# Two slots instead of four for the buffer of stored gates, in a fused feed-forward, attention, feed-forward kernel

## The chip, the cores and the metric

The kernel runs on 1 core of one Trainium2 chip. The metric is device time in microseconds (us) of one execution, as the median of the runs. The engines are TensorE (PE in the profile, its weight loads PEld), VectorE (DVE), ScalarE (ACT), GpSimd (POOL) and SyncE (SP), which here issues all transfers (SPq).

## The reference

The input x is [32, 512, 256] float32: 16,384 tokens, 32 sequences of 512. Three residual layers follow one another:

```
x = x + 0.5 * ffn(layernorm(x))
x = x + attention(layernorm(x))
x = x + 0.5 * ffn(layernorm(x))          # same weights as the first

ffn: mask_logits = (xf @ m1) @ m2 + mb            # per token 16 groups of 64
     quant_mask  = argmax of each group           # one unit of 64 is kept in each group
     res = relu(xf . w1[:, j, quant_mask]) . w2[quant_mask, j, :] + b2

attention (4 heads of 64, 64 slots):
     q = swish(x@Wq); k = swish(x@Wk); v = x@Wv
     f = log_sigmoid(x@Wf) / 8;  s = 1 - exp(f)
     a recurrence over the tokens of a sequence, states decayed by exp(f),
     then a softmax over the slots, a norm per head and @ Wo
```

## The kernel before

The tokens are cut into 128 tiles of 128 rows. The kernel has three phases: the first feed-forward (which also computes the projections of the attention for each tile), the attention, and the second feed-forward. x between phases, the projections (`projected`) and the gates (`gates_d`) go through memory outside the core.

Each engine has its own instruction stream, written out as a `Phase`: a list of pairs (stage, offset). In step s an engine runs its stages in the order of the list, each for tile s + offset. The phase loops over steps (unrolled by 4 in the first), the ends are written out, and the end of one phase is interleaved with the start of the next. Engines meet only through semaphores. `after(eng, sem, t, lag)` makes an engine wait until tile t - lag has passed a stage, `after_dma` until a transfer of tile t - lag in that slot has landed, with one semaphore per slot. `t.slot` is the tile number modulo 2, `t.ring` modulo 4.

In step s of the first phase these stages matter, each engine's in this order:

- SyncE: `norm.load` (s+6), `load_residual` (s), `store` (s-2), `norm.move_blocks` (s+4, four transfers, L287, waits for VectorE's `turn_blocks` of that tile), `norm2.move_blocks` (s-3, four transfers), `store_projected` (s-6, L531), `store_gates` (s-8, L535).
- GpSimd: `add_bias` (s-1, L570), `norm.low` (s+3, L298), `norm.centre` (s+5), `norm2.low` (s-4), `norm2.centre` (s-2), `gate_low` (s-7, L577).
- ScalarE: `norm.high` (s+3, L293), `norm2.high` (s-4, L293), `mid_high` (s, L592, evicts the hidden layer, waits for TensorE's `pick`), `scale_vf` (s-5, L632), `low_high` (s+2, L598 and L599), `swish` (s-5, L605, between two table loads), `gate_softplus` (s-5, L611 to L618), `gate_high` (s-6, L624 and L625, writes `gates_out`).
- VectorE: `finish` (s-2, L689), `gate_logsig` (s-6, L703), statistics (L250), `norm2.turn_blocks` (s-3, L281), L258, `norm.turn_blocks` (s+4, L281), `mid_low` (s, L674, waits for `mid_high`), `low_low` (s+2), `first_max` (s+1, L653), `reached` (s+1, L658), `reject` (s+1, L667).
- TensorE: `up` (s), `pick` (s), `project_vf` (s-5), `low_rank` (s+2), `mask_logits` (s+1), `project_qk` (s-5, waits for `scale_vf`), `down` (s-1, waits for `mid_low`).

`gates_out` holds, per tile, exp of the gate and its logarithm as two float16 halves (L624, L625 on ScalarE, L577 on GpSimd). `store_gates` writes it to `gates_d`, 256 KB a tile. The attention phase reads it back into other buffers.

Of the kernel before, what the change touches and what calls it, by code (L numbers as in the profile page):

```python
# [21 lines left out]
P = 128  # L22
# [32 lines left out]
def after_dma(eng, sems, tile, lag=0):  # L55

    if tile.has(lag):
        eng.wait_ge(sems[tile.slot], tile.half * 16 + 16 * (1 - lag // 2))


def after_ring_dma(eng, sems, tile, lag=0):

    if tile.has(lag):
        back, ring = divmod(tile.ring - lag, 4)
        eng.wait_ge(sems[ring], tile.quarter * 16 + 16 * (1 + back))
# [49 lines left out]
def build(nc, a, out, tiles, d_model, d_ff, d2, d_low, heads):  # L115
# [29 lines left out]
    with ctx:  # L145
        def sb(name, shape, dt=f32):
            return ctx.enter_context(nc.sbuf_tensor(name, shape, dt))
# [7 lines left out]
        def four(name):  # L155
            return [sem(f"{name}{r}") for r in range(4)]
# [38 lines left out]
        absgate = sb("absgate", [P, 2, d_model])  # L195
        lnone = sb("lnone", [P, 2, d_model])
        logsig = sb("logsig", [P, 2, d_model])
        gates_out = sb("gates_out", [P, 4, 2, d_model])
        att_x_res = sb("att_x_res", [P, 2, d_model])
        att_x_out = sb("att_x_out", [P, 2, d_model])  # L200

# [302 lines left out]
        def ffn_phase(src, dst, base, starts_at, low_ps, res_ps, projected=None):  # L504
# [13 lines left out]
            def on_sync(sp):  # L518
                def load_residual(t):

                    after(sp, out_made, t, lag=2)
                    sp.dma_start(x_res[:, t.slot], src_t[t.row]).then_inc(res_loaded[t.slot], 16)

                def store(t):
                    after(sp, out_made, t)
                    sp.dma_start(dst_t[t.row], x_out[:, t.slot]).then_inc(out_stored[t.slot], 16)

                def store_projected(t):
                    after(sp, vf_scaled, t)
                    after(sp, swish_made, t)  # L530
                    sp.dma_start(projected[t.row], qkvf_out[:, t.slot, 0:3]).then_inc(qkvf_stored[t.slot], 16)  # L531

                def store_gates(t):
                    after(sp, S["gate_low"], t)
                    sp.dma_start(gates_by_tile[t.row], gates_out[:, t.ring]).then_inc(gates_stored[t.ring], 16)  # L535

                def begin():
                    if in_first:
                        load_low_rank_in(sp)
                    else:  # L540
                        for s in range(2):
                            sp.wait_ge(att_stored[s], 16 * 16)

                def finish_stores():
                    if in_first:
                        for r in range(4):
                            sp.wait_ge(gates_stored[r], 16 * tiles // 4)
                    for s in range(2):
                        if in_first:
                            sp.wait_ge(qkvf_stored[s], 16 * tiles // 2)  # L550
                        sp.wait_ge(out_stored[s], 16 * (base + tiles) // 2)

                if in_first:
                    stages = [(lambda t: norm.load(sp, t, src_t), 6), (first_only(load_up, sp), 5),
                              (load_residual, 0), (store, -2),
                              (lambda t: norm.move_blocks(sp, t), 4), (first_only(load_down, sp), 3),
                              (first_only(load_attention, sp), 2), (lambda t: norm2.move_blocks(sp, t), -3),
                              (store_projected, -6),
                              (store_gates, -8)]
                else:  # L560
                    stages = [(lambda t: norm.load(sp, t, src_t), 6), (load_residual, 0), (store, -2),
                              (lambda t: norm.move_blocks(sp, t), 4)]
                return Phase(stages, tiles, base, UNROLL, LONGEST_LAG, starts_at, begin, finish_stores)

            def on_gpsimd(pool):
                def add_bias(t):
                    if is_first(t):
                        pool.wait_ge(highs_made, 5)
                    after_dma(pool, res_loaded, t)
                    nc.gpsimd.tensor_tensor(x_res[:, t.slot], x_res[:, t.slot], half_b2[:, :],  # L570
                                            ALU.add).then_inc(res_biased, 1)

                stages = [(add_bias, -1), (lambda t: norm.low(pool, t), 3), (lambda t: norm.centre(pool, t), 5)]
                def gate_low(t):
                    after(pool, S["gate_high"], t)
                    high_low = halves_of(gates_out[:, t.ring])
                    nc.gpsimd.tensor_tensor(high_low[:, 1], logsig[:, t.slot], high_low[:, 0], ALU.subtract  # L577
                                            ).then_inc(S["gate_low"], 1)

                if in_first:  # L580
                    stages += [(lambda t: norm2.low(pool, t), -4), (lambda t: norm2.centre(pool, t), -2), (gate_low, -7),
                               (first_only(make_attention_consts, pool), 0)]
                    return Phase(stages, tiles, base, UNROLL, LONGEST_LAG, starts_at,
                                 lambda: make_ffn_consts(pool))
                return Phase(stages, tiles, base, UNROLL, LONGEST_LAG, starts_at)

            def on_scalar(act):
# [32 lines left out]

                def gate_high(t):
                    after(act, S["gate_logsig"], t)
                    after_ring_dma(act, gates_stored, t, lag=4)
                    nc.scalar.activation(gates_out[:, t.ring, 1], logsig[:, t.slot], ACT.Exp, scale=GATE)  # L624
                    nc.scalar.activation(halves_of(gates_out[:, t.ring])[:, 0], logsig[:, t.slot], ACT.Copy  # L625
                                         ).then_inc(S["gate_high"], 1)

                def scale_vf(t):
# [207 lines left out]
        def attention_phase(src, projected, dst, starts_at):  # L836
# [78 lines left out]
            def on_sync(sp):  # L915
                def load_gates(t):
                    after(sp, S["St_made"], t, lag=4)
                    sp.dma_start(gates[:, t.ring], gates_by_tile[t.row]).then_inc(gates_loaded[t.ring], 16)

                def load_mixed(t):  # L920

                    if t.chunk:
                        after_chunk(sp, S["decay_col_done"], t, LATER, lag=4)
                        sp.dma_start(mixed[:, t.ring], mixed_rows[t.row - 1, :, 0:1]
                                     ).then_inc(mixed_loaded[t.ring], 16)

                def load_qkv(t):

                    after(sp, S["o_done"], t, lag=4)
                    sp.dma_start(qkv[:, t.ring], projected[t.row]).then_inc(qkv_loaded[t.ring], 16)  # L930

                def load_residual(t):
                    after(sp, S["att_res_added"], t, lag=2)
                    sp.dma_start(x_res[:, t.slot], src_t[t.row]).then_inc(res_loaded[t.slot], 16)  # L934

                def store(t):
                    after(sp, S["att_res_added"], t)
                    sp.dma_start(dst_t[t.row], x_out[:, t.slot]).then_inc(att_stored[t.slot], 16)  # L938

                def move_o(t):  # L940
                    after(sp, S["o_turned"], t)
                    for b in range(P // BLOCK):
                        rows = slice(b * BLOCK, (b + 1) * BLOCK)
                        sp.dma_start(oT_32[:, t.slot, :, rows], o_blocks[rows, t.slot]).then_inc(o_moved[t.slot], 16)  # L944

                def begin():
                    for r in range(4):
                        sp.wait_ge(gates_stored[r], 16 * 8)
                    for s in range(2):
                        sp.wait_ge(qkvf_stored[s], 16 * 16)  # L950
                        sp.wait_ge(out_stored[s], 16 * 16)

                def finish_stores():
                    for s in range(2):
                        sp.wait_ge(att_stored[s], 16 * tiles // 2)

                return Phase([(load_residual, -4), (load_qkv, 2), (load_gates, 4), (load_mixed, 4), (store, -5),
                              (move_o, -3)],
                             tiles, base, UNROLL, LONGEST_LAG, starts_at, begin, finish_stores)
# [361 lines left out]
        qk_projected, vf_projected = sem("qk_projected"), sem("vf_projected")  # L1321
        swish_made, vf_scaled = sem("swish_made"), sem("vf_scaled")
        qkvf_stored, qkvf_ps = pair("qkvf_stored"), bank(7)
        gates_stored = four("gates_stored")

        def halves_of(gates):
            return gates[:, 0].bitcast(f16).rearrange("p (n d) -> p n d", n=2)
# [86 lines left out]
```

## Time and profile before

| | |
|---|---|
| time, median of 3 runs | 3092.07 us (3091.74 to 3093.93) |
| profiled execution: time | 3092.07 us |
| profiled execution: span from first to last instruction | 3090.2 us |
| busy share of the span: PE, DVE, POOL, ACT | 96%, 86%, 63%, 56% |
| instructions | 99842 |
| moved by transfers | 387.13 MB, mean 125 GB/s |

The first phase runs from the start to about 1270 us, the attention to about 2200 us, the second feed-forward from there to the end. The busy shares are means over these phases, which have different limits. Matmuls are pipelined and their ends are modelled, so a busy TensorE is not one at its peak. Idle time of an engine that does not set the pace costs nothing.

### The profile page before, as it was taken

To read this page: it belongs to the slowest core of one execution; us is meant where nothing else is said; L and a number is where in the kernel's file an instruction comes from. 1 tells how busy PE (TensorE), PEld (TensorE's weight loads), DVE (VectorE), ACT (ScalarE), POOL (GpSimd) and SP (SyncE) were. 2 spreads that over 40 slices of the span, in tenths; PEclk is the share of its full clock that TensorE was granted. 3 is DMA by queue.
4 is the path that set the end of the run, shared out by engine and by line. 5 is a ranking of instruction groups with operands and counts; after the bars stand their busy time and mean duration, and the time that the engine had idled before them with its cause. 6 is when DMAs were issued, how large, how long until landed. Compare 5 with 4: busy or idle time off the path is not lost. (4 is left out here: it accounts for less than half of the span.)

```text
span 3090.2 us, 99842 instructions
## 1 busy us (share of the span) xinstructions
PE 2957.7 (96%) x34112; PEld 2584.9 (84%) x34112; DVE 2653.7 (86%) x4369; ACT 1719.6 (56%) x4296; POOL 1962.3 (63%) x3063
## 2 busy tenths in 40 slices
PE   3999999999999999889999999999899999999999
PEld 2788888888888888678888888888688888888888
DVE  5899998899999999467777788877799999999998
ACT  2687777777777777755555555555222222222222
POOL 4788888888888887345555555555555555555553
PEclk8999999999999999999999999999999999999999
DMA  3455555555555555546666666666333333333332
GB/s 91 95 140 140 138 139 138 136 136 136 136 136 136 136 137 137 157 141 169 171 167 174 167 175 166 176 168 165 86 78 77 78 75 75 75 75 75 75 77 60
DMA packets 796454, 387.13 MB, mean 125 GB/s; under 512 B 584661, under 2 KB 730453, under 8 KB 796377
## 3 DMA queue, kind: packets, MB, share of 16 engines
q1 hardware_dynamic: 796376, 386.13, 47.7%
q8 instruction: 46, 0.75, 0.1%
q14 instruction: 32, 0.25, 0.0%
HBM read 184.55 MB, written 134.22 MB: 103 GB/s over the span
## 5 line engine op out<-in xcount | busy, mean ns | idle before, releaser
L759 PE MATMUL banks<-ffn_xT_hl,w_hl 128*128 128x128 f16 x12288 | 730.4, 219 | 0.0
L493 PE MATMUL banks<-w_hl,midT_hl 128*128 128x256 f16 x6144 | 715.9, 273 | 6.0 <-DVE low_hl L680 5.4
L759 PEld LDWEIGHTS banks<-ffn_xT_hl,w_hl 128*128 128x128 f16 x12288 | 705.0, 98 | 4.0 <-issue 0.5
L493 PEld LDWEIGHTS banks<-w_hl,midT_hl 128*128 128x128 f16 x6144 | 597.0, 98 | 76.7 <-DVE midT_hl L674 7.2
L653 DVE TENSOR_TENSOR_SCAN runmax<-restart,banks 128x1024 f32<-128x1024 f32 x256 | 585.4, 2287 | 8.1 <-PE banks L739 0.2
L592 ACT ACTIVATE midT_hl<-banks 128x1024 f16<-128x1024 f32 x256 | 261.9, 1023 | 297.3 <-PE banks L771 297.3
L674 DVE SCALAR_TENSOR_TENSOR midT_hl<-banks,midT_hl 128x1024 f16<-128x1024 f32 x256 | 312.0, 1219 | 95.6 <-ACT midT_hl L592 95.5
L298 POOL TENSOR_TENSOR ffn_xT_hl<-ffn_xT,ffn_xT_hl 128x256 f16<-128x256 f32 x256 | 187.7, 733 | 300.5 <-ACT ffn_xT_hl L293 298.0
L658 DVE TENSOR_TENSOR step<-runmax 128x1024 bf16<-128x1024 f32 x256 | 338.7, 1323 | 8.9
L493 PE MATMUL banks<-wqkfv_hl,att_xT_hl 128*128 128x512 f16 (+1 forms) x1536 | 293.3, 327 | 0.6 <-ACT qkvf_out L605 0.6
L570 POOL TENSOR_TENSOR x_res<-x_res,half_b 128x256 f32<-128x256 f32 x256 | 271.5, 1060 | 17.1 <-DMA x_res<-x 16.9
L1033 ACT ACTIVATE prob<-logit,minus_top 128x64 f32<-128x64 f32 x512 | 172.1, 337 | 162.8 <-DVE minus_top L1097 162.8
L598 ACT ACTIVATE low_hl<-banks 128x128 f16<-128x128 f32 x256 | 70.2, 274 | 338.8 <-PE banks L493 338.8
L262 POOL TENSOR_TENSOR ffn_var_eps<-ffn_moments,eps_col 128x1 f32<-128x1 f32 x256 | 50.0, 195 | 299.5 <-DVE ffn_moments L258 299.5
L293 ACT ACTIVATE ffn_xT_hl<-ffn_xT 128x256 f16<-128x256 f32 x256 | 104.8, 409 | 235.0 <-DMA ffn_xT<-ffn_blocks 235.0
L667 DVE TENSOR_TENSOR unpicked<-step 128x1024 bf16<-128x1024 bf16 x256 | 219.6, 858 | 6.9
L266 POOL TENSOR_TENSOR ffn_rstd<-ffn_var_eps,minus_half 128x1 f32<-128x1 f32 x256 | 193.7, 756 | 20.1
L737 PE MATMUL banks<-m_high,low_hl 128*128 128x512 f16 x512 | 196.0, 383 | 7.8 <-issue 5.5
L1082 DVE TENSOR_TENSOR masked<-banks,causal 128x1024 f32<-128x1024 f32 (+1 forms) x130 | 157.1, 1208 | 48.9 <-PE banks L1197 48.9
L493 PEld LDWEIGHTS banks<-wqkfv_hl,att_xT_hl 128*128 128x128 f16 x1536 | 140.2, 98 | 67.9 <-issue 1.9
L739 PE MATMUL banks<-m_low_mb,low_h 128*128 128x512 f16 x512 | 196.1, 383 | 0.0
L274 POOL TENSOR_TENSOR ffn_xn<-ffn_xc,ffn_rstd 128x256 f32<-128x256 f32 x256 | 159.5, 623 | 34.0
(137 smaller groups left out, 6531.1 us busy)
## 6 DMA issues: line engine op xcount, KB each, us to landing
projected<-qkvf_out SPq DMA_DIRECT2D x128, 384.0 KB, 2.4
qkv<-projected SPq DMA_DIRECT2D x128, 384.0 KB, 3.4
ffn_xT<-ffn_blocks SPq DMA_DIRECT2D x1024, 32.0 KB, 2.0
gates_d<-gates_out SPq DMA_DIRECT2D x128, 256.0 KB, 2.8
gates<-gates_d SPq DMA_DIRECT2D x128, 256.0 KB, 3.5
x_in<-in_L_attn_x SPq DMA_DIRECT2D x128, 128.0 KB, 2.6
x_res<-in_L_attn_x SPq DMA_DIRECT2D x128, 128.0 KB, 2.3
x<-x_out SPq DMA_DIRECT2D x128, 128.0 KB, 2.2
```

The lines of the kernel that those rows point to most:

```text
L266: nc.gpsimd.tensor_tensor(self.rstd[:, t.slot], self.var_eps[:, t.slot], minus_half[:, 0:1], ALU.pow).then_inc(self.rstd_made, 1)
L298: nc.gpsimd.tensor_tensor(self.xT_hl[:, t.ring, 1], self.xT[:, t.slot], self.xT_hl[:, t.ring, 0], ALU.subtract).then_inc(self.low_made, 1)
L493: last = nc.tensor.matmul(dst, left(lp, k), right(rp, k), start=(k == 0 and lp == rp), stop=(k == blocks - 1 and lp == 1))
L570: nc.gpsimd.tensor_tensor(x_res[:, t.slot], x_res[:, t.slot], half_b2[:, :], ALU.add).then_inc(res_biased, 1)
L592: nc.scalar.activation(midT_hl[:, t.slot, 0], mid_ps[t.slot], ACT.Relu).then_inc(mid_high_made, 1)
L653: nc.vector.tensor_tensor_scan(runmax[:, :], restart[:, :], logits_ps[:, :], FLOOR, ALU.add, ALU.max).then_inc(runmax_made, 1)
L658: nc.vector.tensor_tensor(step[:, :, 1:d2 + 1], groups, groups[:, :, d2 - 1:d2].broadcast_to([P, GROUPS, d2]), ALU.is_equal).then_inc(step ...
L667: nc.vector.tensor_tensor(unpicked[:, t.slot].rearrange("p (g d) -> p g d", g=GROUPS), step[:, :, 0:d2], step[:, :, 1:d2 + 1], ALU.is_ge). ...
L674: nc.vector.scalar_tensor_tensor(midT_hl[:, t.slot, 1], mid_ps[t.slot], 0.0, midT_hl[:, t.slot, 0], ALU.max, ALU.subtract).then_inc(mid_lo ...
L737: nc.tensor.matmul(logits_ps[:, cols], low_hl[:, t.slot], m2_high2[:, cols], start=True, stop=False)
L739: last = nc.tensor.matmul(logits_ps[:, cols], low_h1[:, t.slot], m2_low_mb[:, cols], start=False, stop=True)
L759: nc.tensor.matmul(mid_ps[t.slot][:, cols], w1_hl[:, wp, k, cols], xT_hl[:, t.ring, xp, k], start=(c % PER_BANK == 0 and k == 0 and wp == xp),
```

## The change

`gates_out` has two slots (by `t.slot`) where it had four (by `t.ring`), and two semaphores `gates_stored` instead of four. ScalarE's `gate_high` waits for the store of the tile two before its own, where it waited for the one four before. SyncE's two collective waits for these stores, at the end of the first phase and at the start of the attention, count on two semaphores instead of four.

```
-        gates_out = sb("gates_out", [P, 4, 2, d_model])
+        gates_out = sb("gates_out", [P, 2, 2, d_model])
...
                 def store_gates(t):
                     after(sp, S["gate_low"], t)
-                    sp.dma_start(gates_by_tile[t.row], gates_out[:, t.ring]).then_inc(gates_stored[t.ring], 16)
+                    sp.dma_start(gates_by_tile[t.row], gates_out[:, t.slot]).then_inc(gates_stored[t.slot], 16)
...
                 def finish_stores():
-                    if in_first:
-                        for r in range(4):
-                            sp.wait_ge(gates_stored[r], 16 * tiles // 4)
                     for s in range(2):
                         if in_first:
                             sp.wait_ge(qkvf_stored[s], 16 * tiles // 2)
+                            sp.wait_ge(gates_stored[s], 16 * tiles // 2)
                         sp.wait_ge(out_stored[s], 16 * (base + tiles) // 2)
...
                 def gate_low(t):
                     after(pool, S["gate_high"], t)
-                    high_low = halves_of(gates_out[:, t.ring])
+                    high_low = halves_of(gates_out[:, t.slot])
...
                 def gate_high(t):
                     after(act, S["gate_logsig"], t)
-                    after_ring_dma(act, gates_stored, t, lag=4)
-                    nc.scalar.activation(gates_out[:, t.ring, 1], logsig[:, t.slot], ACT.Exp, scale=GATE)
-                    nc.scalar.activation(halves_of(gates_out[:, t.ring])[:, 0], logsig[:, t.slot], ACT.Copy
+                    after_dma(act, gates_stored, t, lag=2)
+                    nc.scalar.activation(gates_out[:, t.slot, 1], logsig[:, t.slot], ACT.Exp, scale=GATE)
+                    nc.scalar.activation(halves_of(gates_out[:, t.slot])[:, 0], logsig[:, t.slot], ACT.Copy
                                          ).then_inc(S["gate_high"], 1)
...
                 def begin():
-                    for r in range(4):
-                        sp.wait_ge(gates_stored[r], 16 * 8)
                     for s in range(2):
                         sp.wait_ge(qkvf_stored[s], 16 * 16)
+                        sp.wait_ge(gates_stored[s], 16 * 16)
                         sp.wait_ge(out_stored[s], 16 * 16)
...
-        gates_stored = four("gates_stored")
+        gates_stored = pair("gates_stored")
```

## Rows read from the trace of the kernel before

**Rows 1.** Busy time by stretch: stretch, its length, engines busy (instructions), clock, transfers.

```profile
100.00:600.00 500.00, 500.00 (x5952) 419.88 (x5951) 451.14 (x680) 396.60 (x731) 403.34 (x627) 1.00 0.51 135
```

**Rows 2.** Instructions of `midT_hl` on ScalarE, 160 to 1180 us.

```profile
L592 ACT ACTIVATE midT_hl<-banks x106: 1024/1024/1025, 167.0 to 1171.2; 128x1024 f16<-128x1024 f32 x106
```

**Rows 3.** Waits, 160 to 1180 us: total us, times, longest.

```profile
ACT midT_hl L592 <- PE banks L771: 136.4, 105, 1.4
DVE midT_hl L674 <- ACT midT_hl L592: 67.6, 104, 0.8
...
SPq L287 <- DVE ffn_blocks L281: 111.7, 104, 1.2
```

**Rows 4.** SyncE's queue in order of time: start, length in us.

```profile
607.40 2.60 SPq L287 DMA_DIRECT2D ffn_xT<-ffn_blocks  x4
610.04 2.58 SPq L287 DMA_DIRECT2D att_xT<-att_blocks  x4
...
613.49 0.34 SPq L535 DMA_DIRECT2D gates_d<-gates_out  x1
```

**Rows 5.** ScalarE in order of time.

```profile
604.25 0.40 ACT L624 ACTIVATE gates_out<-logsig 128x256 f32<-128x256 f32 x1
...
605.17 0.40 ACT L293 ACTIVATE att_xT_hl<-att_xT 128x256 f16<-128x256 f32 x1
606.87 1.02 ACT L592 ACTIVATE midT_hl<-banks 128x1024 f16<-128x1024 f32 x1 [1.29 <-PE banks L771]
608.16 0.60 ACT L632 ACTIVATE qkvf_out<-banks 128x512 f32<-128x512 f32 x1 [0.27 <-PE banks L493]
...
613.82 0.40 ACT L624 ACTIVATE gates_out<-logsig 128x256 f32<-128x256 f32 x1
...
616.43 1.02 ACT L592 ACTIVATE midT_hl<-banks 128x1024 f16<-128x1024 f32 x1 [1.29 <-PE banks L771]
```

**Rows 6.** Issue to landing of the stores of `gates_out`, 160 to 1180 us.

```profile
DMA to landing us min/median/max: 2.5/2.7/3.3
```

**Rows 7.** VectorE in order of time.

```profile
598.36 1.23 DVE L674 SCALAR_TENSOR_TENSOR midT_hl<-banks,midT_hl 128x1024 f16<-128x1024 f32 x1 [0.73 <-ACT midT_hl L592]
...
602.26 1.64 DVE L658 TENSOR_TENSOR step<-runmax 128x1024 bf16<-128x1024 f32 x1
...
606.96 0.41 DVE L281 STREAM_TRANSPOSE ffn_blocks<-ffn_xn 128x256 f32<-128x256 f32 x1
607.92 1.22 DVE L674 SCALAR_TENSOR_TENSOR midT_hl<-banks,midT_hl 128x1024 f16<-128x1024 f32 x1 [0.55 <-ACT midT_hl L592]
...
611.83 1.23 DVE L658 TENSOR_TENSOR step<-runmax 128x1024 bf16<-128x1024 f32 x1
...
616.26 0.41 DVE L281 STREAM_TRANSPOSE ffn_blocks<-ffn_xn 128x256 f32<-128x256 f32 x1
```

**Rows 8.** TensorE in order of time: the start of `project_qk`.

```profile
618.72 0.83 PE L493 MATMUL banks<-att_xT_hl,wqkfv_hl 128*128 128x128 f16 x12
```

**Rows 9.** ScalarE and SyncE in order of time, at the first store of `gates_out`.

```profile
135.57 0.40 ACT L624 ACTIVATE gates_out<-logsig 128x256 f32<-128x256 f32 x1
...
135.73 0.43 SPq L535 DMA_DIRECT2D gates_d<-gates_out  x1
```

**Rows 10.** SyncE and ScalarE in order of time, where the attention begins.

```profile
1277.80 0.43 SPq L535 DMA_DIRECT2D gates_d<-gates_out  x1
...
1279.34 0.40 ACT L624 ACTIVATE gates_out<-logsig 128x256 f32<-128x256 f32 x1
```

**Rows 11.** GpSimd in order of time: `gate_low` twice.

```profile
602.14 0.67 POOL L577 TENSOR_TENSOR gates_out<-logsig,gates_out 128x256 f16<-128x256 f32 x1
...
611.88 1.70 POOL L577 TENSOR_TENSOR gates_out<-logsig,gates_out 128x256 f16<-128x256 f32 x1
```

**Rows 12.** VectorE in order of time, a late step.

```profile
1201.03 1.22 DVE L674 SCALAR_TENSOR_TENSOR midT_hl<-banks,midT_hl 128x1024 f16<-128x1024 f32 x1 [0.71 <-ACT midT_hl L592]
...
1210.13 0.41 DVE L281 STREAM_TRANSPOSE ffn_blocks<-ffn_xn 128x256 f32<-128x256 f32 x1
```

More of the change, by code:

```diff
@@ L197, in build @@
         logsig = sb("logsig", [P, 2, d_model])
-        gates_out = sb("gates_out", [P, 4, 2, d_model])
+        gates_out = sb("gates_out", [P, 2, 2, d_model])
         att_x_res = sb("att_x_res", [P, 2, d_model])
@@ L534, in store_gates @@
                     after(sp, S["gate_low"], t)
-                    sp.dma_start(gates_by_tile[t.row], gates_out[:, t.ring]).then_inc(gates_stored[t.ring], 16)
+                    sp.dma_start(gates_by_tile[t.row], gates_out[:, t.slot]).then_inc(gates_stored[t.slot], 16)
                 def begin():
@@ L544, in finish_stores @@
                 def finish_stores():
-                    if in_first:
-                        for r in range(4):
-                            sp.wait_ge(gates_stored[r], 16 * tiles // 4)
                     for s in range(2):
@@ L550, in finish_stores @@
                             sp.wait_ge(qkvf_stored[s], 16 * tiles // 2)
+                            sp.wait_ge(gates_stored[s], 16 * tiles // 2)
                         sp.wait_ge(out_stored[s], 16 * (base + tiles) // 2)
@@ L575, in gate_low @@
                     after(pool, S["gate_high"], t)
-                    high_low = halves_of(gates_out[:, t.ring])
+                    high_low = halves_of(gates_out[:, t.slot])
                     nc.gpsimd.tensor_tensor(high_low[:, 1], logsig[:, t.slot], high_low[:, 0], ALU.subtract
@@ L622, in gate_high @@
                     after(act, S["gate_logsig"], t)
-                    after_ring_dma(act, gates_stored, t, lag=4)
-                    nc.scalar.activation(gates_out[:, t.ring, 1], logsig[:, t.slot], ACT.Exp, scale=GATE)
-                    nc.scalar.activation(halves_of(gates_out[:, t.ring])[:, 0], logsig[:, t.slot], ACT.Copy
+                    after_dma(act, gates_stored, t, lag=2)
+                    nc.scalar.activation(gates_out[:, t.slot, 1], logsig[:, t.slot], ACT.Exp, scale=GATE)
+                    nc.scalar.activation(halves_of(gates_out[:, t.slot])[:, 0], logsig[:, t.slot], ACT.Copy
                                          ).then_inc(S["gate_high"], 1)
@@ L946, in begin @@
                 def begin():
-                    for r in range(4):
-                        sp.wait_ge(gates_stored[r], 16 * 8)
                     for s in range(2):
                         sp.wait_ge(qkvf_stored[s], 16 * 16)
+                        sp.wait_ge(gates_stored[s], 16 * 16)
                         sp.wait_ge(out_stored[s], 16 * 16)
@@ L1323, in build @@
         qkvf_stored, qkvf_ps = pair("qkvf_stored"), bank(7)
-        gates_stored = four("gates_stored")
+        gates_stored = pair("gates_stored")
         def halves_of(gates):
```

## Prediction

> **What bounds the kernel now.** I read the page first, then the busy time by stretch, then the waits of the first feed-forward phase, and last the order of time on each engine around 600 us, where nothing of the start is left. The busy time by stretch shows TensorE busy for all of a 500 us stretch at full clock [rows 1], so in this phase TensorE sets the pace. A step (one tile) takes (1171.2 - 167.0) / 105 = 9.564 us, from the first and last start of the 106 evictions of line 592 [rows 2]. The others follow closely: the waits [rows 3] show ScalarE held up 105 times by TensorE before that eviction (136.4 us, 1.3 us a step), VectorE 104 times by ScalarE (67.6 us, 0.65 us a step), and SyncE's queue 104 times by VectorE's `ffn_blocks` (111.7 us, 1.1 us a step). So ScalarE, VectorE and SyncE have about one microsecond of room in a step, no more. That room is what the change must fit into.
>
> **The change part by part.** No arithmetic, transfer or engine assignment changes. Both versions issue the same 128 stores and 256 writes of `gates_out`. What changes is when a slot of `gates_out` may be written again: ScalarE's `gate_high` of tile t waits for the store of tile t-2 instead of t-4.
>
> Which two instructions meet? In step s ScalarE ends with `gate_high` of tile s-6. SyncE's step s ends with `store_gates` of tile s-8. These are exactly two tiles apart, so the new wait is for the store of the same step. In time: SyncE issues it at 613.49 [rows 4] and ScalarE's `gate_high` of the same step starts at 613.82 [rows 5]. (That both belong to one step follows from SyncE's L287 at 607.40, which moves the blocks that VectorE turned in that step, and from the eviction at 606.87.) A store lands 2.5 to 3.3 us after its issue, median 2.7 [rows 6]. With 0.03 us for the semaphore to be seen (VectorE's turn ends 606.96 + 0.41 = 607.37, SyncE issues at 607.40 [rows 4, 7]) `gate_high` could start at 613.49 + 2.73 = 616.22, not 613.82: 2.4 us late. With four slots the store waited for had been issued two steps earlier, which is why that wait appears nowhere.
>
> Behind the waiting instruction on ScalarE are the second half of `gate_high`, the two L293 copies of the next step and then `mid_high`, the eviction of line 592. From `gate_high` to the second L293 is 605.17 - 604.25 = 0.92 us, and one more pitch of 0.31 (0.92 / 3) gives 1.23 us. So `mid_high` starts at 616.22 + 1.23 = 617.45 instead of 616.43 [rows 5], 1.0 us late after its room of 1.3 us is used up. VectorE's L674 waits for it, and TensorE's `project_qk` waits for `scale_vf` behind it: 617.45 + 1.29 + 0.60 = 619.34, against a start at 618.72 before [rows 8]. TensorE thus loses about 0.6 us at the first occurrence.
>
> The question is what happens over many steps, and here the wait closes a ring:
> - VectorE ends `turn_blocks` at step s. SyncE was waiting for it, then issues eight block moves and two stores back to back. From 607.37 to the gates store at 613.49 is 6.12 us [rows 4, 7].
> - Store lands and is seen: 2.73 us [rows 6].
> - ScalarE from `gate_high` to the `mid_high` of step s+1: 1.23 us. From there to VectorE's `mid_low`: 607.92 - 606.87 = 1.05 us [rows 5, 7].
> - VectorE from `mid_low` of step s+1 to the end of `turn_blocks` of step s+2, all in order and almost without a gap: 607.92 to 616.26 + 0.41 = 8.75 us, or 598.36 to 607.37 = 9.01 us [rows 7]. The two lengths alternate. The longer one has an L658 of 1.64 instead of 1.23 us. Two such rings run interleaved (even and odd steps) on engines that work in order, so the slower sets the pace: I take 9.01.
>
> The sum is 6.12 + 2.73 + 1.23 + 1.05 + 9.01 = 20.14 us for two steps, 10.07 us a step. Before, two steps take 19.13 us. So a step becomes 0.506 us longer, and TensorE now waits that long in each. The first wait is that of tile 2, where the store of tile 0 is issued at 135.73 and `gate_high` starts at 135.57 [rows 9], so it binds at once, at step 8. The last step with a `turn_blocks` of this phase is 123, as stage offset 4 of 128 tiles gives. 123 - 8 = 115 steps x 0.506 = 58.2 us.
>
> At the end of the phase SyncE no longer moves `ffn` blocks and issues the store earlier. Only where the attention phase's loads begin it is close again: a store at 1277.80 lands 1280.5, and the `gate_high` of its step starts at 1279.34 [rows 10], 1.2 us late. I add 1 us (0 to 5, since SyncE's queue there is irregular). Attention and the second feed-forward phase do not touch `gates_out`. The waits at the start of attention and at the end ask for the same stores (32 tiles, 128 tiles), two waits instead of four, hidden behind the other waits there: 0. The 4 KB per partition and the two semaphores saved cost and give nothing that a row shows: 0.
>
> Against the profiled execution (3092.07 us, of which 3090.2 are the span; it is also the median of the three runs): 3092.1 + 58.2 + 1 = 3151 us.
>
> **Bounds of the unknown terms.** VectorE's stretch is the least certain, because its two-input operations and GpSimd's lengthen each other: L658 takes 1.23 or 1.64 us, GpSimd's L577 0.67 or 1.70 [rows 7, 11]. ScalarE's copies reach GpSimd later than now (measured from `turn_blocks`, some 1.6 us), so the overlaps will shift. Shortest: 8.75, with a landing of 2.5: ring 19.68, 9.84 a step, +32 us, 3124. Longest: 9.51 us, the stretch from 1201.03 to 1210.13 + 0.41 [rows 12], with a landing of 2.8: ring 20.74, 10.37 a step, +93 us, 3185. I stay at 9.01, which is in the middle of the phase's ordinary pattern.
>
> The page SBUF — State Buffer of the Trainium skill ("SBUF: two separate sides") says that VectorE and GpSimd take a shared port pair as an exclusive lock, and that whoever starts first makes the other wait. These rows agree: the 1.64 us L658 started at 602.26 with L577 in flight until 602.81, and the 1.70 us L577 started just after an L658. By this rule the shift would put a 0.67 us GpSimd operation ahead of L658 or not, which moves the sum by up to 0.3 us a step, inside the bounds above.
>
> **Rivals.**
> - *The store is hidden anyway, no change (3092).* Place: ScalarE's idle 1.3 us before L592 takes up the wait. It decides at a ring of 19.13 us, 1.0 us less than mine. For it: the wait of 2.4 us is nominally off TensorE, and half of it does fit. Against: even the shortest ring of rows is 19.68. The page Trainium Kernel Development and Optimization of the Trainium skill ("Best Practices") advises double-buffering for overlapping transfers with compute, which would let one expect two slots to be enough. Here the transfer of the same step is the one waited for, so two slots overlap it with only part of a step.
> - *Short ring (about 3108).* VectorE and GpSimd get out of each other's way as the step grows: an estimated stretch 0.3 us below 8.75 with a 2.5 us landing gives 9.69 a step, +15 us. For it: there is more slack for both. Against: the shorter of the two lengths that alternate [rows 7] is 8.75.
> - *TensorE pays its first stall in every step (3168).* 0.62-0.66 us x 115 = 71 to 76 us. For it: that is what one step alone shows. Against: SyncE's and VectorE's next events move with it, over two steps.
> - *Contention decides (3210).* One more GpSimd operation of 0.67 us falls ahead of VectorE's two-input operations in every ring: 9.51 + 0.67, ring 21.34, 10.67 a step, +127 us. Against: GpSimd has room for its own work, and each overlap costs one of the two only.
>
> **How the numbers follow.** The ring with lengths between the bounds: 0.78. Short ring: 0.08. No change: 0.03. TensorE's stall in every step: 0.05 (it ends inside the range). Contention: 0.06. The range goes from 3120 (a little under the short bound, as every term was measured with less queueing or more) to 3187 (the long bound with the transition's few us): it leaves out 0.17. About 0.2% (6 us) is what a measurement can tell from no change. Slower 0.96, same 0.02, faster 0.02: a gain would need an effect of the memory layout that no row shows.
>
> **What the changed kernel's profile would show.** A step of 10.0 to 10.1 us between the starts of L592. ScalarE idle before L624, 10.07 - 1.23 - (6.95 - 0.27) = 2.2 us each or somewhat more, 126 times, some 270 to 310 us, put down to the store `gates_d`. No wait of L592 for TensorE any more. TensorE idle about 0.5 us a step, before `project_qk`, for `qkvf_out` L632. VectorE idle about 1.1 us before L674 instead of 0.65. The other phases unchanged in length. I would be wrong if the store landed sooner, if it were issued before `turn_blocks`, or if VectorE's stretch left 8.75 to 9.5 us.

## The result, and the profile after

The changed kernel takes 3169.75 us (median of 4 runs, 3163.51 to 3170.76), the kernel before 3092.66 us in the same comparison: a ratio of 1.0245, 95% interval 1.0227 to 1.0263, 77 us slower. The profiled execution took 3169.87 us with a span of 3168.1. In `after` the code of the first phase stands two or three lines higher: L624 is now L622, L592 is L590, L674 is L672, L703 is L701, L577 is L575.

First the waits between 160 and 1180 us, as in [rows 3]: who waited for what, us in total, times, longest.

```profile
ACT gates_out L622 <- DMA gates_d<-gates_out: 240.8, 99, 3.5
POOL ffn_xT_hl L298 <- ACT ffn_xT_hl L293: 181.0, 99, 2.9
DVE midT_hl L672 <- ACT midT_hl L590: 105.1, 63, 2.1
PEld banks L493 <- ACT qkvf_out L630: 81.3, 54, 1.9
PE banks L493 <- ACT qkvf_out L630: 56.1, 53, 1.4
```

The first line did not exist before: in 99 steps of the window `gate_high` waits for a store of `gates_out`. The eviction of the hidden layer no longer waits for TensorE (136.4 us in [rows 3], no line here), and TensorE now waits for ScalarE's `scale_vf` in about every second step. SyncE's queue of the same window:

```profile
SPq L287 <- DVE ffn_blocks L281: 116.5, 100, 1.3
SPq L522 <- DVE x_out L687: 81.9, 52, 2.0
```

It still waits for VectorE's `turn_blocks` in every step, which is the other half of the ring. In every second step it also waits, before that, for VectorE's `finish` (28.5 us in 52 waits before). This second wait ends before the one for `turn_blocks` and so costs nothing here, but it comes back in c1 below.

The evictions of the same window, and TensorE's busy time in the stretch of [rows 1] (second column PE):

```profile
L590 ACT ACTIVATE midT_hl<-banks x99: 999/1002/1005, 169.5 to 1169.2; 128x1024 f16<-128x1024 f32 x99
```

```profile
100.00:600.00 500.00, 474.61 (x5599) 392.72 (x5598) 431.38 (x639) 368.20 (x688) 381.12 (x587) 1.00 0.48 127
```

(1169.2 - 169.5) / 98 = 10.20 us a step, against 9.564 from [rows 2]. TensorE is idle for 25.4 of 500 us, 0.52 us a step, at the same full clock, so the clock has no part in it. The other 0.12 of the 0.64 us a step does not show as idle time: TensorE's records are busy for 474.6 us in 49.0 steps, 9.68 us a step against 9.56. Why was not followed.

Then ScalarE and VectorE of the changed kernel in order of time (start, length in us; the wait in brackets):

```profile
607.47 0.42 ACT L622 ACTIVATE gates_out<-logsig 128x256 f32<-128x256 f32 x1 [3.19 <-DMA gates_d<-gates_out]
...
608.72 1.00 ACT L590 ACTIVATE midT_hl<-banks 128x1024 f16<-128x1024 f32 x1
...
616.48 0.42 ACT L622 ACTIVATE gates_out<-logsig 128x256 f32<-128x256 f32 x1 [1.41 <-DMA gates_d<-gates_out]
...
617.72 1.00 ACT L590 ACTIVATE midT_hl<-banks 128x1024 f16<-128x1024 f32 x1
...
627.99 0.42 ACT L622 ACTIVATE gates_out<-logsig 128x256 f32<-128x256 f32 x1 [3.40 <-DMA gates_d<-gates_out]
...
629.24 1.00 ACT L590 ACTIVATE midT_hl<-banks 128x1024 f16<-128x1024 f32 x1
```

```profile
609.75 1.23 DVE L672 SCALAR_TENSOR_TENSOR midT_hl<-banks,midT_hl 128x1024 f16<-128x1024 f32 x1 [1.98 <-ACT midT_hl L590]
...
618.57 0.41 DVE L281 STREAM_TRANSPOSE ffn_blocks<-ffn_xn 128x256 f32<-128x256 f32 x1
618.91 1.19 DVE L672 SCALAR_TENSOR_TENSOR midT_hl<-banks,midT_hl 128x1024 f16<-128x1024 f32 x1
...
627.77 0.41 DVE L281 STREAM_TRANSPOSE ffn_blocks<-ffn_xn 128x256 f32<-128x256 f32 x1
630.27 1.23 DVE L672 SCALAR_TENSOR_TENSOR midT_hl<-banks,midT_hl 128x1024 f16<-128x1024 f32 x1 [2.08 <-ACT midT_hl L590]
```

The steps are not equal. The evictions start 9.00 and then 11.52 us apart, and the wait is short in one step and long in the next. These are the two interleaved rings of the even and the odd steps. In one of them VectorE waits 2.0 us for the eviction in each round (609.75, 630.27), so every link of that ring is tight. The other trails it as closely as VectorE allows: at 618.91 VectorE comes too late to wait, which is a little slack in that ring. Over two steps both take the same time.

The ring in numbers, as means of both rings between 160 and 1180 us, each from the starts of the instructions named. They are good to some 0.03 us, as the last line shows:

| us | before | after |
|---|---|---|
| end of `turn_blocks` to issue of the gates store | 6.17 | 6.16 |
| issue to `gate_high` | not linked | 2.79 |
| `gate_high` to `mid_high` | 2.63, of which 1.29 waiting | 1.25 |
| `mid_high` to `mid_low` | 1.06 | 1.07 |
| `mid_low` to end of `turn_blocks` (VectorE's stretch) | 8.91 | 9.16 |
| sum, and two steps | - , 19.13 | 20.43, 20.40 |

That the intervals add up to two steps is no proof in itself, since they follow one another. What they show is that the room of before (the wait of 1.29 us) is gone from the ring. Whether each interval really costs half of its length per step is what the experiments test.

The span grew by 77.9 us. The first phase took 74.0 of it: L592 started from 51.1 to 1266.5 us before, L590 from 50.8 to 1340.2 after. ScalarE's first `expG` (an exponential that only the attention phase computes) comes 76.1 us later than before (1362.5 against 1286.4), its last 77.6 us later.

### The profile page after: what moved, and what is told of

It reads as the page before. It is cut to its first block and busy times, and to the rows that moved or that the text cites. A ratio compares the mean times of both kernels' runs of the same rounds, so it can differ in the third digit from the quotient of the medians.

```text
span 3168.1 us, 99842 instructions
## 1 busy us (share of the span) xinstructions
PE 2972.7 (94%) x34112; PEld 2583.9 (82%) x34112; DVE 2672.8 (84%) x4369; ACT 1712.7 (54%) x4296; POOL 1975.6 (62%) x3063
## 5 line engine op out<-in xcount | busy, mean ns | idle before, releaser
L298 POOL TENSOR_TENSOR ffn_xT_hl<-ffn_xT,ffn_xT_hl 128x256 f16<-128x256 f32 x256 | 178.0, 695 | 455.1 <-ACT ffn_xT_hl L293 455.1
L672 DVE SCALAR_TENSOR_TENSOR midT_hl<-banks,midT_hl 128x1024 f16<-128x1024 f32 x256 | 311.3, 1216 | 146.0 <-ACT midT_hl L590 143.9
L656 DVE TENSOR_TENSOR step<-runmax 128x1024 bf16<-128x1024 f32 x256 | 344.8, 1347 | 8.9
L590 ACT ACTIVATE midT_hl<-banks 128x1024 f16<-128x1024 f32 x256 | 259.6, 1014 | 148.1 <-PE banks L769 147.8
L568 POOL TENSOR_TENSOR x_res<-x_res,half_b 128x256 f32<-128x256 f32 x256 | 232.0, 906 | 17.1 <-DMA x_res<-x 16.9
L293 ACT ACTIVATE ffn_xT_hl<-ffn_xT 128x256 f16<-128x256 f32 x256 | 105.1, 410 | 228.8 <-DMA ffn_xT<-ffn_blocks 228.8
L622 ACT ACTIVATE gates_out<-logsig 128x256 f32<-128x256 f32 x128 | 53.4, 417 | 284.9 <-DMA gates_d<-gates_out 282.6
L1079 DVE TENSOR_TENSOR masked<-banks,causal 128x1024 f32<-128x1024 f32 (+1 forms) x130 | 157.1, 1208 | 52.3 <-PE banks L1194 52.2
L493 PEld LDWEIGHTS banks<-att_xT_hl,wqkfv_hl 128*128 128x128 f16 x1536 | 91.2, 98 | 121.7 <-ACT qkvf_out L630 108.4
```

The costliest lines, as they stand in the source:

```text
L298: nc.gpsimd.tensor_tensor(self.xT_hl[:, t.ring, 1], self.xT[:, t.slot], self.xT_hl[:, t.ring, 0], ALU.subtract).then_inc(self.low_made, 1)
L493: last = nc.tensor.matmul(dst, left(lp, k), right(rp, k), start=(k == 0 and lp == rp), stop=(k == blocks - 1 and lp == 1))
L590: nc.scalar.activation(midT_hl[:, t.slot, 0], mid_ps[t.slot], ACT.Relu).then_inc(mid_high_made, 1)
L656: nc.vector.tensor_tensor(step[:, :, 1:d2 + 1], groups, groups[:, :, d2 - 1:d2].broadcast_to([P, GROUPS, d2]), ALU.is_equal).then_inc(step ...
L672: nc.vector.scalar_tensor_tensor(midT_hl[:, t.slot, 1], mid_ps[t.slot], 0.0, midT_hl[:, t.slot, 0], ALU.max, ALU.subtract).then_inc(mid_lo ...
```

## The experiments

Differences are between medians, against the kernel before on the same chip. "Step" is from the first and last eviction between 160 and 1180 us, as above. All start from the changed kernel unless said otherwise.

**The wait alone (a1).** The kernel before, four slots and four semaphores:

```
-                    after_ring_dma(act, gates_stored, t, lag=4)
+                    after_ring_dma(act, gates_stored, t, lag=2)
```

> The kernel before with its four slots and four semaphores; only the wait of gate_high is for the store of tile t-2. If the wait is the whole cause, this is the changed kernel's time, 3165 to 3172 us, with a step of about 10.2 us. If the smaller buffer, its place in memory or the two semaphores have a part, it lies clearly below 3165, at 3092 if they are all of it.

Measured: 3164.98 us against 3088.49, ratio 1.0251 (1.0234 to 1.0268), +76.5 us. Its step is 10.18 us. Its waits of the window:

```profile
ACT gates_out L624 <- DMA gates_d<-gates_out: 243.0, 99, 3.7
```

So the wait is the whole cause, as far as these runs can tell. The smaller buffer, its address and the two semaphores have no part that can be measured.

**Three tiles back (a2).** The kernel before with `lag=3` in the same place.

> The kernel before with four slots; gate_high waits for the store of tile t-3, which was issued a step earlier (near 603.8 in the trace of before, landed 606.5, against a gate_high at 613.8). The wait should be over 7 us before it is asked for: 3090 to 3095 us. If any wait closer than four tiles costs something in itself, it lies above 3100.

Measured: 3089.48 against 3088.49 us, ratio 1.0002 (0.9992 to 1.0012). No wait for the stores appears. Of the three distances run (four, three and two tiles back) only the last costs anything, with the store at the end of SyncE's step. That it is the store of the same step does not decide by itself, as the next two runs show.

**The store at the head of SyncE's step (b1).**

```
-                    stages = [(lambda t: norm.load(sp, t, src_t), 6), (first_only(load_up, sp), 5),
+                    stages = [(store_gates, -8), (lambda t: norm.load(sp, t, src_t), 6), (first_only(load_up, sp), 5),
...
-                              (store_projected, -6),
-                              (store_gates, -8)]
+                              (store_projected, -6)]
```

> The changed kernel (two slots) with store_gates at the head of SyncE's step instead of its end, so that it doesn't stand behind the wait for VectorE's turn_blocks and the eight block moves. The store goes out about 9 us earlier. By the ring nothing of the loss should be left: 3090 to 3096 us. If two slots cost something by themselves, it stays near 3170.

Measured: 3088.81 against 3088.49 us, ratio 1.0002 (0.9991 to 1.0012). Two slots cost nothing when the store doesn't stand behind the wait for `turn_blocks`, although it is still the store of the same step that is waited for. ScalarE's wait before the eviction is TensorE's again:

```profile
ACT midT_hl L589 <- PE banks L768: 138.6, 107, 1.4
```

This is the version to keep if the 4 KB per partition are wanted.

**The store one place earlier (b2).** `store_gates` ahead of `store_projected`, everything else as changed.

```
-                              (store_projected, -6),
-                              (store_gates, -8)]
+                              (store_gates, -8),
+                              (store_projected, -6)]
```

> The changed kernel with store_gates one place earlier in SyncE's step, ahead of store_projected: the store goes out 0.55 us earlier (612.95 instead of 613.49 in the trace of before). By the ring over two steps, measured at 20.43 us in the changed kernel, it shrinks to 19.88 us, 9.94 us a step, so the loss is 115 x 0.38 = 43 us and some 3 us outside: 3137 us, 3130 to 3145. If each step paid its own lateness (0.64 us a step in the changed kernel), 0.55 us of it would go and 10 us stay: 3105.

Measured: 3092.43 against 3088.49 us, ratio 1.0008 (0.9997 to 1.0019), step 9.57. Both expectations missed by far. SyncE's queue in order of time, and the time from issue to landing of the gates stores in the window (min/median/max):

```profile
612.42 0.46 SPq L535 DMA_DIRECT2D gates_d<-gates_out  x1
613.20 0.34 SPq L531 DMA_DIRECT2D projected<-qkvf_out  x1
```

```profile
DMA to landing us min/median/max: 2.1/2.2/2.4
```

The store goes out 5.50 us after `turn_blocks` instead of 6.16, and it also lands in 2.2 us instead of 2.7 [rows 6]. That second gain was not in the expectation. With both the ring is 5.50 + 2.23 + 1.24 + 1.04 + 9.02 = 19.03 us, just under TensorE's 19.13. The 1.24 is what `gate_high` to `mid_high` takes at its shortest; on average it takes 1.35 here. So the ring no longer decides, but only just, and `gate_high` still waits for its store, at no cost that stands out of the noise:

```profile
ACT gates_out L622 <- DMA gates_d<-gates_out: 98.8, 76, 3.5
```

The ring stands, the landing was taken for a constant and isn't.

**The same issue time, another neighbour (f1).** To part landing from issue, `store_projected` goes between the two groups of block moves and the gates store stays last.

```
-                              (first_only(load_attention, sp), 2), (lambda t: norm2.move_blocks(sp, t), -3),
-                              (store_projected, -6),
+                              (first_only(load_attention, sp), 2), (store_projected, -6),
+                              (lambda t: norm2.move_blocks(sp, t), -3),
```

> The changed kernel with store_projected between the two groups of block moves, store_gates last as before. The gates store is issued at the same place in the step (6.1 us after turn_blocks), but no longer right behind the 384 KB store of projected. If that neighbour is what makes its landing 2.7 instead of 2.2 us, the ring is 19.93 us, 9.96 a step: before + 49 us. If the landing is a matter of the issue time alone, it stays at 2.7 and the time at before + 77.

Measured: 3133.56 against 3091.98 us, ratio 1.0131 (1.0114 to 1.0147), +41.6 us, step 9.88. Issue 6.18 us after `turn_blocks`, as in the changed kernel, and the landing:

```profile
DMA to landing us min/median/max: 2.0/2.1/2.3
```

So the 256 KB store lands 0.6 us later when the 384 KB one was issued 0.55 us ahead of it. Is it the size of the neighbour or the time between the two? Here and in b2 the neighbour is a 32 KB block move issued 0.80 us ahead. In b1 the neighbour is the 384 KB store again, at distances that differ from step to step: issued 0.55 us ahead the landing takes 2.77 us (median of 28), 0.78 us ahead 2.48 (26), 0.94 us ahead 2.17 (27), 1.26 us ahead 2.02 (26). At about the same distance, 0.8 us, the block move leaves 2.1 us and the 384 KB store 2.5, so both count. The issue-to-`gate_high` interval fell by 0.59 us (2.79 to 2.20), the other four together by 0.06, and the step by 0.32: half, as a ring over two steps says.

**The copies out of the ring (c2).** ScalarE's two copies one step earlier, ahead of `gate_high`.

```
-                    stages = [high, (first_only(round_up, act), 3), (lambda t: norm2.high(act, t, qk_projected), -4),
+                    stages = [(first_only(round_up, act), 3),
...
-                              (swish, -5), (gate_softplus, -5), (gate_high, -6),
+                              (swish, -5), (gate_softplus, -5), (lambda t: norm.high(act, t, mid_picked), 4),
+                              (lambda t: norm2.high(act, t, qk_projected), -3), (gate_high, -6),
```

> The changed kernel with ScalarE's two L293 copies ahead of gate_high (each one step earlier) instead of between gate_high and mid_high. Ring: 20.43 - 0.62 = 19.81 us, 9.91 a step, before + 40 us and some 3 us outside. If the lateness of these copies is also why VectorE's stretch grew from 8.91 to 9.16 us (GpSimd's work comes later and collides), it goes back and the loss is before + 28 us; by per-step lateness (0.64 us less 0.62) nothing would be left.

Measured: 3119.68 against 3091.98 us, ratio 1.0090 (1.0073 to 1.0107), +27.7 us, step 9.79. `gate_high` to `mid_high` is 0.63 us, and VectorE's stretch is 8.96 us. 0.62 + 0.20 us out of the ring, 0.41 us out of the step. The second of the two ring numbers came in. Its reason, that the copies' lateness lengthens the stretch, isn't shown by it, as the next run tells. In the per-step theory nothing would have been left of the loss.

**Two more copies in the ring (d1).** Each of the first phase's two `high` stages first makes a copy into the low half, which GpSimd overwrites.

```
-            def high(self, act, t, read):
+            def high(self, act, t, read, again=False):
...
                 after(act, read, t, lag=4)
+                if again:
+                    nc.scalar.activation(self.xT_hl[:, t.ring, 1], self.xT[:, t.slot], ACT.Copy)
...
-                high = (lambda t: norm.high(act, t, mid_picked), 3)
+                high = (lambda t: norm.high(act, t, mid_picked, in_first), 3)
...
```

> The changed kernel with two more copies of 0.31 us pitch on ScalarE between gate_high and mid_high (the results are overwritten by the low halves, nothing else changes). Ring over two steps: 20.43 + 0.62 = 21.05 us, 10.53 a step, 115 x 0.96 = 111 us and 3 outside: before + 114 us. If each step pays for itself, 0.62 x 115 = 71 us come on top of 77: before + 148 us. If ScalarE has room for them, before + 77.

Measured: 3190.66 against 3091.98 us, ratio 1.0321 (1.0302 to 1.0341), +98.7 us, step 10.39. `gate_high` to `mid_high` is 1.85 us (+0.60), VectorE's stretch 8.92 us (-0.24), the handover (`mid_high` to `mid_low`) 1.03 us (-0.04): half of the sum is +0.16, and the step grew by 0.19. The per-step theory (+148) is out, and so is room on ScalarE (+77). The expectation of +114 missed because the stretch went back, although the copies are now later than ever. Later copies do not by themselves make the stretch longer.

**VectorE's stretch (c1).** `turn_blocks` of the first feed-forward moved to the head of VectorE's group.

```
-                    stages = [(finish, -2), (gate_logsig, -6), (lambda t: norm.stats(dve, t), 5),
+                    stages = [(lambda t: norm.turn_blocks(dve, t), 4), (finish, -2), (gate_logsig, -6), (lambda t: norm.stats(dve, t), 5),
...
-                              (lambda t: norm.turn_blocks(dve, t), 4), (first_only(rest_of_low_rank_out, dve), 4),
+                              (first_only(rest_of_low_rank_out, dve), 4),
```

> The changed kernel with VectorE's turn_blocks moved from the end to the head of its group, ahead of finish, so that SyncE starts its moves some 2.4 us earlier in each step; the store keeps its place and its neighbours. The ring over two steps loses 2.4 of its measured 20.43 us, 18.0, below the 19.13 us of TensorE's two steps: the time of before, within 5 us. If VectorE's stretch is not in the ring, the time stays 70 us or more above before.

Measured: 3120.64 against 3091.98 us, ratio 1.0089 (1.0072 to 1.0106), +28.7 us, step 9.78. 48 of 77 us went, where all but 5 were expected to go. SyncE's only wait in the window is now the one for `finish`, longer and twice as often as in the changed kernel (81.9 us in 52 waits):

```profile
SPq L522 <- DVE x_out L687: 160.5, 104, 2.7
```

`load_residual` and `store` stand ahead of the moves in SyncE's queue and wait for VectorE's `finish`. The moves start 1.40 us after `turn_blocks`, and the ring closes over `finish` instead: 6.77 + 7.55 + 2.77 + 1.40 + 1.05 = 19.54 us, two steps 19.56.

**That wait taken out too (c3).** As c1, with `load_residual` and `store` behind the gates store:

```
-                              (load_residual, 0), (store, -2),
...
-                              (store_gates, -8)]
+                              (store_gates, -8), (load_residual, 0), (store, -2)]
```

> As c1 (turn_blocks at the head of VectorE's group), and SyncE's load_residual and store behind the gates store instead of ahead of the block moves. In c1 the moves started 1.40 us after turn_blocks, held up by the wait for finish (L522 for x_out, 160.5 us), which put the ring at 19.5 us. Without that wait the moves start with turn_blocks, the gates store 6.15 us after it: ring 6.77 + 6.15 + 2.77 + 1.25 + 1.05 = 18.0 us, below TensorE's 19.13: the time of before within 5 us. If it stays at before + 29, c1's loss comes from elsewhere.

Measured: 3097.37 against 3090.18 us, ratio 1.0025 (1.0013 to 1.0036), step 9.56, that of the kernel before. So the ring no longer decides. The remaining 7 us, a little over what was expected, lie outside the steady steps: the first `expG` of the attention comes at 1288.5 instead of 1286.4 us and the last at 2164.4 instead of 2160.7. Why was not followed.

**Collisions with GpSimd (g1, g2).** In g1 GpSimd's `add_bias` of the first phase works on 16 of 256 columns, in g2 `gate_low` as well.

```
-                    nc.gpsimd.tensor_tensor(x_res[:, t.slot], x_res[:, t.slot], half_b2[:, :],
+                    cols = slice(0, 16 if in_first else d_model)
+                    nc.gpsimd.tensor_tensor(x_res[:, t.slot, cols], x_res[:, t.slot, cols], half_b2[:, cols],
```

> The changed kernel with GpSimd's add_bias on 16 of 256 columns in the first phase (it leaves out the bias of the others). If collisions with GpSimd are what makes VectorE's logsig (L701) 0.68 us on average instead of 0.52 before, it falls to 0.45 or less, VectorE's stretch from 9.16 to some 8.9, the step by half of that: 12 to 15 us less, before + 62 to 65. If the stretch has grown for another reason, it stays at before + 77.

> As g1, and gate_low on 16 of 256 columns too (it leaves out the low half of the logarithm of the gate in the others; the buffer is zeroed once at the start). L656 has then no long GpSimd operation with two inputs beside it and should be 1.23 us in nearly every step: a stretch near 8.5 us, a ring of 19.8, 9.9 a step: before + 39 to 45. If the two operations do not matter: before + 77.

Measured: g1 3157.09 against 3090.18 us, ratio 1.0212 (1.0195 to 1.0229), +66.9 us, step 10.10, stretch 8.88. g2 3142.43, ratio 1.0176 (1.0159 to 1.0193), +52.3 us, step 9.98, stretch 8.60. VectorE's operations with two inputs in SBUF, first in the kernel before (count, busy us, mean ns, idle us), then in the changed one, and those that g1 and g2 made shorter or left long:

```profile
L658 DVE TENSOR_TENSOR step<-runmax 128x1024 bf16<-128x1024 f32 x107 | 151.5, 1416 | 3.7
...
L667 DVE TENSOR_TENSOR unpicked<-step 128x1024 bf16<-128x1024 bf16 x107 | 113.9, 1064 | 6.1
L703 DVE SCALAR_TENSOR_TENSOR logsig<-qkvf_out,lnone 128x256 f32<-128x256 f32 x107 | 55.7, 521 | 0.2 <-POOL gates_out L577 0.2
```

```profile
L656 DVE TENSOR_TENSOR step<-runmax 128x1024 bf16<-128x1024 f32 x100 | 147.3, 1473 | 3.5
...
L665 DVE TENSOR_TENSOR unpicked<-step 128x1024 bf16<-128x1024 bf16 x100 | 102.3, 1023 | 5.6
L701 DVE SCALAR_TENSOR_TENSOR logsig<-qkvf_out,lnone 128x256 f32<-128x256 f32 x100 | 68.4, 684 | 5.1 <-POOL gates_out L575 5.1
```

```profile
L702 DVE SCALAR_TENSOR_TENSOR logsig<-qkvf_out,lnone 128x256 f32<-128x256 f32 x101 | 42.1, 416 | 12.7 <-POOL gates_out L576 12.7
```

```profile
L658 DVE TENSOR_TENSOR step<-runmax 128x1024 bf16<-128x1024 f32 x102 | 155.5, 1525 | 3.5
...
L667 DVE TENSOR_TENSOR unpicked<-step 128x1024 bf16<-128x1024 bf16 x102 | 72.6, 712 | 5.8
```

The `logsig` operation grew from 521 to 684 ns with the change, and fell to 416 when `add_bias` was narrow, at the expected saving within 2 to 5 us. The traces show the same from the other side: before, `add_bias` was running when `logsig` started in about half of the steps (621 ns on average, 408 in the others), after the change in all 100. So `add_bias` is what lengthened it. g2 missed its expectation of +39 to 45 us, and only its total went the right way: the comparison (L656 in the changed kernel) stayed long (1525 ns, not 1230), and it was the `unpicked` operation (1023 to 712 ns) that became shorter. The expectation had left out one neighbour of the comparison. In g2's trace another GpSimd operation, L274 of `norm2.centre`, is running when the comparison starts, in all 102 steps. In the changed kernel it is in 78 of 100, with 1542 ns on average against 1227 in the other 22. Narrowing L274 was not tried.

## Why the prediction was right, and where its sizes were off

- **Which wait, and that it binds at once.** Right. 282.6 us in 118 waits over the whole phase, against 270 to 310 in 126 forecast. The store of 133.75 us is waited for at once (`gate_high` at 136.76, after 2.62 us). a1 shows that nothing else of the change matters.
- **The ring over two steps.** Right, and shown from several sides: taken out at SyncE (b1), at the landing (f1), at ScalarE (c2), lengthened there (d1), shortened at VectorE (c1, c3). In f1, c2 and d1 the step moved by half of what was put into the ring or taken out, less what VectorE's stretch gave back, to within 0.03 us. No other interval took up the difference, as it would have if there had been room anywhere. The rival in which TensorE pays its first stall in every step had forecast 3168 us, closer to the measured 3169.75 than the 3151 of the ring. That is luck, and the time alone could not have told them apart. The experiments do: d1 gave +98.7 us where this rival wanted +148, c2 left +27.7 where it wanted nothing.
- **The size of the ring.** 20.14 us forecast, 20.43 measured, 10.20 instead of 10.07 a step. Half of the 0.29 us is the term "VectorE's stretch": 9.01 taken, 9.16 measured. The rest is 0.06 on the landing with its semaphore, 0.04 and 0.02 on SyncE's and ScalarE's intervals, and 0.02 on the handover. 115 x (0.29 / 2) = 17 us, most of the 19 us between 3151 and 3169.75. The range's long bound (9.51) covered it. Part of the 0.15 us was there before the change. The prediction took the longer of the two alternating lengths from one step of 9.01 us, and over the window that ring's stretch has a mean of 9.07 in the kernel before. In the changed kernel it is the ring with every link tight, and its links are 6.17 + 2.83 + 1.24 + 1.03 + 9.14 = 20.41 us.
- **Why the stretch grew.** The prediction let the overlaps of GpSimd and VectorE shift without saying which way. On the mean of both rings (8.91 to 9.16) `logsig` grew by 0.16 us, the comparison by 0.06, 0.05 us of waiting for `gate_low` came in, and `unpicked` shrank by 0.04. Most of this growth is in the ring that had room: its stretch went from 8.75 to 9.19, that of the tight one from 9.07 to 9.14. The page SBUF — State Buffer of the Trainium skill ("SBUF: two separate sides") has a VectorE operation with two inputs in SBUF and a GpSimd operation that reads SBUF lock each other out. The trace agrees for `logsig`: 684 ns beside the full `add_bias`, 416 beside the narrow one. The sign of the growth isn't given by the lateness of the copies alone (d1).
- **The transition.** 1 us forecast, in the range 0 to 5. The part outside the evictions grew by 77.9 - 74.0 = 3.9 us, of which 1.5 us between the first and last `expG`, in the attention phase, where 0 was forecast. It stays unexplained.
- **The picture.** TensorE's idle time of 0.52 us a step, VectorE's mean wait of 105.1 / 99 = 1.06 us and the vanished wait of the eviction came as forecast. That steps would alternate between some 9 and 11 us was not seen ahead. It changes nothing over two steps.
- **The other rivals.** *No change* wanted a ring 1.0 us shorter. It was near: b2 got there by moving one store by one place. *Short ring* wanted VectorE's stretch at 8.45 us and *contention* at 10.18; it measured 9.16. (The contention rival's time is also misadded: 127 us on 3092 is 3219, not 3210. It changes nothing else.) Double-buffering is not too little as such. b1 and b2 run with two slots at the old time, with the store still issued in the very step that waits for it. Two slots are too few when that store goes out so late in the step that its landing closes a ring longer than two of TensorE's steps.

## What to carry to other kernels

When a buffer gets fewer slots, find which store the writer now waits for and in which step that store is issued: if it is the same step, two slots may still be enough (b1, b2), and the ring tells. Follow the queue of the issuing engine back until the chain meets the writer again, and divide the sum by the number of steps it spans. The loss begins where that quotient passes the step of the engine that set the pace before, and every microsecond in the ring beyond it costs its share in each step. The cheapest cure is the order of the issuing queue: a store whose data are ready should not stand behind a wait for something else (b1), nor, where its landing is waited for, right behind a bigger store (b2, f1).

## What the runs showed of the hardware that was not expected

- The landing of a 256 KB store depends on the one before it in the queue: median 2.7 us when a 384 KB store was issued 0.55 us ahead, 2.1 and 2.2 us behind a 32 KB block move (f1, b2), and falling from 2.77 to 2.02 us as the 384 KB store was issued 0.55 to 1.26 us ahead (b1). The 384 KB store put behind took 2.6 instead of 2.4 us (b2).
- `unpicked` (128x1024, bf16) took 712 ns on average with `add_bias` and `gate_low` narrow (g2), against 1064 ns in the kernel before, 1023 in the changed one and 1007 in g1. Between 160 and 1180 us of the kernel before it was never under 0.9 us. In c2, with GpSimd's operations at full width but at other times, it took some 0.71 us in half of the steps, and the comparison ahead of it 1.67.
